# ScalarE takes every scaling of the token block's norms in an audio-tower kernel

## The edit

Before, each norm's six scalings were divided: DVE did the three tiles of chunk 0 as (x - mean) * rstd, ACT the three of chunk 1 as rstd * x + shift, with shift = -mean * rstd computed by DVE. After, ACT does all six, chunk 0 first, in the ACT form. DVE still computes shift. One semaphore, counted once per chunk, takes the place of two.

```diff
 def normed(p, norm, s, c):
-    return after(("norm", "norm_act")[c], p, 2 * norm + s + 1)
+    return after("norm", p, 4 * norm + 2 * s + c + 1)
...
 # ScalarE
 def normalise(norm, s):
     act.wait_ge(*after("shift_ready", p, 2 * norm + s + 1))
-    for j, i in enumerate(tiles_of(1)):
-        last = A(ntm[s][0:TOK, i, :], PS[0:TOK, a_bank(p, s, 1), j * D:(j + 1) * D], ACT.Identity,
-                 bias=shift[s][0:TOK, i:i + 1], scale=rstd[s][0:TOK, i:i + 1])
-    last.then_inc(sig("norm_act", p), 1)
+    for c in range(NCH):
+        for j, i in enumerate(tiles_of(c)):
+            last = A(ntm[s][0:TOK, i, :], PS[0:TOK, a_bank(p, s, c), j * D:(j + 1) * D], ACT.Identity,
+                     bias=shift[s][0:TOK, i:i + 1], scale=rstd[s][0:TOK, i:i + 1])
+        last.then_inc(sig("norm", p), 1)
...
 # VectorE
 def normalise(norm, s):
     dve.wait_ge(*after("rstd_ready", p, 2 * norm + s + 1))
     V.scalar_tensor_tensor(shift[s][0:TOK, :], mv[s][0:TOK, :, 0], -1.0, rstd[s][0:TOK, :], ALU.mult,
                            ALU.mult).then_inc(sig("shift_ready", p), 1)
-    if norm == 2:
-        dve.wait_ge(*after("h_copied", p, sc(s, 0) + 1))
-    for j, i in enumerate(tiles_of(0)):
-        last = V.tensor_scalar(ntm[s][0:TOK, i, :], PS[0:TOK, a_bank(p, s, 0), j * D:(j + 1) * D],
-                               mv[s][0:TOK, i, 0:1], rstd[s][0:TOK, i:i + 1],
-                               ALU.subtract, ALU.mult)
-    last.then_inc(sig("norm", p), 1)
```

More of the change, by code:

```diff
@@ L140 @@
     "h1_ready h2_ready r1_ready y_ready g_ready r2_ready z_ready pooled h_copied n3_ready stats var_ready "
-    "eps_added rstd_ready shift_ready norm norm_act pe_compress pe_conv pe_expand pe_t pe_back pe_ff1 pe_ff2").split()
+    "eps_added rstd_ready shift_ready norm pe_compress pe_conv pe_expand pe_t pe_back pe_ff1 pe_ff2").split()
 PER_PAIR = dict(
@@ L145 @@
     in_exp=8, in_relu=8, q_ready=4, k_ready=4, v_ready=4, ktm_ready=4, lam_exp=2, lam_step=6, lam_ready=2, log_ready=2,
-    earlier_sum=8, earlier_ready=2, cum_clipped=2, dk_ready=2, dk4_ready=2, vd_ready=2, stats=12, var_ready=6, eps_added=6, rstd_ready=6, shift_ready=6, norm=6, norm_act=6,
+    earlier_sum=8, earlier_ready=2, cum_clipped=2, dk_ready=2, dk4_ready=2, vd_ready=2, stats=12, var_ready=6, eps_added=6, rstd_ready=6, shift_ready=6, norm=12,
     pe_compress=2, pe_conv=2, pe_expand=4, pe_t=12, pe_back=12, pe_ff1=2, pe_ff2=4, pe_q=4, pe_k=4, pe_v=4, pe_tk=4,
```

## The program it belongs to

```python
h = silu(conv1d(xt, w_compress, b_compress))
h = silu(conv1d(h, w_main, b_main, padding=1))
h = conv1d(h, w_expand, b_expand)
y = layer_norm(h + identity, g_conv_norm, b_conv_norm)      # norm 0
ff = gelu(y @ w_ff1.T + b_ff1) @ w_ff2.T + b_ff2
y = layer_norm(ff + y, g_ff_norm, b_ff_norm)                # norm 1
h = max over three neighbouring tokens of y                 # pooling
... attention(_layernorm(h)) ...                            # norm 2
```

## Baseline

| what | before |
|---|---|
| median of 3 runs | 645.5 us (645.37 to 647.39) |
| profiled execution, its own time | 648.11 us |
| its span in the trace | 646.3 us |
| PE busy | 580.5 us, 90% |
| DVE busy | 481.3 us, 74% |
| ACT busy | 253.4 us, 39% |
| POOL busy | 200.1 us, 31% |
| chain that ended last | PE 65%, DVE 20%, ACT 7%, issue 3%, POOL 3% |

### One profiled run, no edit

The page is one execution under the profiler, slowest core; times in us unless marked ns, Lnnn a source line. Parts: engine busy times, 40 slices in busy tenths (PEclk is TensorE's granted clock), DMA queues, the critical chain, the costliest instruction groups (busy, mean ns, idle before and its releaser), DMA issues.

```text
span 646.3 us, 10488 instructions
## 1 busy us (share of the span) xinstructions
PE 580.5 (90%) x3728; PEld 414.6 (64%) x3728; DVE 481.3 (74%) x1616; ACT 253.4 (39%) x632; POOL 200.1 (31%) x274
## 2 busy tenths in 40 slices
PE   5758779985999999899999999898999989989994
PEld 2436465554666688667667678676567867778772
DVE  0597885659898579998986588998865397874573
ACT  1638861074525454453425443554123420235000
POOL 1541263105525040444225211445141132233000
PEclk9987869997899999999999999999799989979998
DMA  7100000000010000000000000000000000000000
GB/s 278 48 2 1 2 0 2 2 2 1 0 49 2 1 3 1 1 25 1 25 2 2 1 1 2 13 12 7 19 1 1 1 2 10 16 24 1 1 24 24
DMA packets 8152, 9.75 MB, mean 15 GB/s; under 512 B 307, under 2 KB 6309, under 8 KB 8101
## 3 DMA queue, kind: packets, MB, share of 16 engines
q1 hardware_dynamic: 8100, 9.09, 4.5%
HBM read 6.03 MB, written 3.06 MB: 14 GB/s over the span
## 4 chain that ended last, share of the span: by engine, by line
PE 65%; DVE 20%; ACT 7%; issue 3%; POOL 3%; DMA 1%; POOLq 0%; SPq 0%; ACTq 0%; DVEq 0%
PE PS L712 8%; PE PS L869 5%; PE PS L742 5%; PE PS L737 5%; PE PS L871 5%; PE PS L870 5%; PE PS L824 4%; PE PS L847 3%; PE PS L825 3%; PE PS L826 3%; PE PS L536 2%; PE PS L561 2%; PE PS L749 2%; DVE kept L1427 2%; DVE kept L1286 2%
## 5 line engine op out<-in xcount | busy, mean ns | idle before, releaser
L869 PE MATMUL PS<-w_hi,h_hi 128*125 128x512 f32 x192 | 82.5, 430 | 9.4 <-DVE acc L1427 9.2
L1427 DVE SCALAR_TENSOR_TENSOR kept<-PS,comb,kept 125x128 f32<-125x128 f32 x192 | 65.9, 343 | 18.5 <-PE PS L871 18.4
L871 PE MATMUL PS<-w_hi,h_lo 128*125 128x512 f32 x192 | 76.5, 398 | 0.0
L870 PE MATMUL PS<-w_lo,h_hi 128*125 128x512 f32 x192 | 76.2, 397 | 0.0
L1227 DVE TENSOR_TENSOR sm<-PS,weights 125x500 f32<-125x500 f32 x96 | 60.5, 672 | 18.7 <-PE PS L712 17.4
L462 POOL TENSOR_TENSOR q_own<-q,weights 128x500 f32<-128x500 f32 x48 | 51.1, 1074 | 54.6 <-PE PS L712 54.5
L824 PE MATMUL PS<-f_hi,w_hi 128*128 128x250 f32 x192 | 63.4, 330 | 3.9 <-DVE h_shared L1399 2.6
L1050 ACT ACTIVATE sil<-PS 128x250 f32<-128x250 f32 x96 | 36.1, 380 | 64.4 <-PE PS L826 63.2
L869 PEld LDWEIGHTS PS<-w_hi,h_hi 128*125 128x125 f32 x192 | 36.0, 187 | 33.8 <-DVE acc L1427 24.9
L712 PE MATMUL PS<-q_own,k 64*125 64x500 f32 x192 | 55.4, 643 | 2.1 <-POOL q_own L462 2.1
L825 PE MATMUL PS<-f_lo,w_hi 128*128 128x250 f32 x192 | 55.9, 291 | 0.0
(11 more groups left out here) (208 smaller groups left out, 1248.1 us busy)
## 6 DMA issues: line engine op xcount, KB each, us to landing
out<-kept SPq DMA_DIRECT2D x8, 312.5 KB
x<-x_cm SPq DMA_DIRECT2D x6, 375.0 KB, 3.8
kept<-wsplit SPq DMA_DIRECT2D x4, 384.0 KB, 8.8
weights<-wpack SPq DMA_DIRECT2D x1, 884.0 KB, 7.6
sm<-x_cm SPq DMA_DIRECT2D x2, 375.0 KB, 5.8
out<-kept SPq DMA_DIRECT2D x8, 61.5 KB
weights<-wpack SPq DMA_DIRECT2D x1, 456.0 KB, 3.6
q_own<-wpack SPq DMA_DIRECT2D x2, 4.5 KB
```

What stands on the lines that cost most here:

```text
L869: mm(dst, hi, part("expert_out", 0, col, col + BANK), start=hh == 0, stop=False)
L870: mm(dst, hi, part("expert_out", 1, col, col + BANK), start=False, stop=False)
L871: last = mm(dst, lo, part("expert_out", 0, col, col + BANK), start=False, stop=hh == 1)
L1427: V.scalar_tensor_tensor(dst, src, share, dst, ALU.mult, ALU.add).then_inc(S["acc"], 1)
```

## Forecast, written ahead of the run

Latency was taken to rule until about 95 us and a nearly full PE later, the time being PE's stream plus its waits: 645.5 + 7.0 - 3.0 + 0.5 = 650.0 us, range 644.5 to 655.0.

## On the chip

New time over old: 1.0237, so slower.

| | before | after |
|---|---|---|
| median | 646.4 us (4 runs, 645.37 to 649.24) | 661.3 us (4 runs, 659.53 to 665.64) |
| ratio | | 1.0237, 95% interval 1.0191 to 1.0283 |
| span of the profiled execution | 646.3 us | 660.9 us |
| PE, DVE, ACT busy | 580.5, 481.3, 253.4 us | 582.7, 460.2, 278.2 us |

The change made the kernel 2.4% slower, about 15 us; 650.0 us was forecast, in a range of 644.5 to 655.0. The work moved as expected: DVE lost 21 us and ACT gained 25. PE was busy for 2.2 us more and idle for 12.4 us more (78.2 against 65.8 us).

What follows compares the result with a forecast made beforehand.

Steps and rivals of the forecast that it cites:

- 2.5 us of net gain: Pairs 2 and 3: 3.0 us of gain from the relieved DVE, less 0.5 us of loss where ACT comes late.
- The start, 7.0 us: Until about 95 us: the norm's second half is ready about 1.05 us later, on the path; plus 7.0 us.
- The four norms near 45 us: Second norm of pair 0, first of pair 1: four ACT groups on the chain become eight; plus 3.7 us.
- The last norm of pair 0: In the start, on the path: costs 1.0 us.
- The two later ones of pair 1: In the start: about 1.3 us together, DVE's relief ahead of the value additions paying part back.
- The first norm: First norm of pair 0, at 28.55 us: costs 1.0 us.
- 3.0 us of gain: Pairs 2 and 3: twelve norm steps each take a DVE group away, DVE standing on the chain at 265.19 us.
- 0.5 us of loss where ACT comes late: Later stage, pairs 2 and 3: ACT comes late for the next unit; 0.5 us of loss.
- strongest way to faster: Start's interleaving swallows all but 2 us, relieved DVE returns 5.5 us later: 642 us; chance 0.13 of faster by over 0.3%.
- the later return of 5.5 us: Part of the way to faster: after the start, the relieved DVE returns 5.5 us.

## Looking back

### Why the prediction was wrong

The prediction said: the start costs 7.0 us, because the two halves of a norm no longer run side by side; later the relieved VectorE gives 3.0 us back and ScalarE's lateness costs 0.5; in sum 650.0 us. Measured: 661.3 us against 646.4, ratio 1.0237 (1.0191 to 1.0283). The direction was right; the forecast rise of 4.5 us is less than a third of the measured 15. The step that failed is the later stage, put at 2.5 us of net gain and measured as 4.2 us of loss, and the start was too small by 3 us.

**Main cause.** One engine doing all six tiles takes 2.10 to 2.21 us where two engines side by side took about 1.15. In the first hundred microseconds the norms stand on the chain of waits, and so does this added time; later four of the twelve norms pass on about 1 us each. The engine's order holds up what stands behind the norm by the same 1.05 us. By the starts of the same GpSimd instructions in the two traces the change is 8.7 us late at 87.5 us, 10.0 at 145 and 14.1 at 404. With the divided norm kept and only two unused activations behind it on ScalarE, 1.0 us a norm, the kernel lost 11.1 of those 14.1 us (4.5 us between 145 and 193 us, at a granted clock of 0.78 against 0.89, are taken off, as a kernel whose edit acts only behind 192 us loses 4.7 us there too), though TensorE got all tiles on time. With all six tiles on VectorE instead, ratio 1.0205 (1.0114 to 1.0296), the lateness was 7.2 us at 87.5 and, less the same 4.5 us, 14.3 at 404. So it is not a fault of ScalarE as such.

**The start, 7.0 us: the mechanism held, the size was too small.** It cost 10.0 us up to 145 us; with the change in pairs 0 and 1 alone, 10.4 us, and nothing more between 193 and 404 us. The four norms near 45 us were put at 3.7 us and cost 4.2 (+1.9 to +6.1 us), as four more ScalarE groups of 1.05 us. The last norm of pair 0 was put at 1.0: its piece on the chain grew from 0.97 us (three tiles, VectorE) to 2.21 (six, ScalarE), and between 55 and 69 us the lateness grew by 2.2. The two later ones of pair 1, put at 1.3, added 0.4 us up to 87.5 and 1.2 up to 145. What the sum left out is TensorE's clock. The first norm was put at 1.0 us and cost 1.9: 0.55 of waiting, and 1.39 because sixteen matmuls behind it took 5.15 us instead of 3.76 at a granted clock of 0.59 (mostly 1.2 GHz) where it had been 1.00 (2.4 GHz). The eight matmuls of the next feed-forward took 2.23 us instead of 1.48, and the first scores of the attention 2.03 instead of 1.15 and 1.66 instead of 1.30. These add up to 3.4 us; other matmuls ran faster than before (four of the attention's projections in 1.43 us instead of 2.39), and in all TensorE was busy for 119.5 us instead of 115.4 with the same 680 matmuls, and idle for 5.9 us more. The first norm's slow stretch goes with the late second chunk: in 33 to 37 us the granted clock was 0.59, 0.62 and 0.63 in the three kernels in which one engine does all six tiles there, and 0.94 to 1.00 in the five with the norm divided. With two unused activations in place of the change it was 1.00, and the first norm cost 0.1 us instead of 1.9.

**"3.0 us of gain" later: this step failed.** It read a piece of VectorE work on the chain at 265 us, and 9.2 us of TensorE's waits for VectorE's sums, as if VectorE limited the later stage. With chunk 0's scaling left out there altogether, the ratio was 0.9998 (0.9956 to 1.004) and the drift between 193 and 404 us 0.2 us. The wait for the sums went from 9.2 to 11.1 us with the change. The change did win 0.7 us in 262 to 300 us, but at a granted clock of 1.00 against 0.95, and with three unused activations and VectorE not relieved the same stretch won 0.6 us at 1.00; with VectorE relieved and the clock at 0.95 it won 0.3. So at most 0.3 us of gain is left of the 3.0: in the later stage VectorE was given time that it spent waiting.

**"0.5 us of loss where ACT comes late": this step failed by about a factor of eight.** TensorE is 38.4 of 40 us busy there, and the prediction took a busy TensorE for cover. But its order is fixed, and ScalarE's copy of the attention's `v` stands behind the norm. So TensorE stops anyway: steps of 0.9 to 1.05 us at the norms of 206, 232, 351 and 372 us (times of before) and one of 0.6 at 240; the other seven norms were covered. With the change in pairs 2 and 3 alone the profiled execution drifts from +0.6 to +4.8 us between 193 and 404 us, 4.2 us where 0.5 was forecast, and the ratio is 1.0122 (1.0042 to 1.0202).

**The "strongest way to faster"** let the start's interleaving swallow all but 2 us. It left 10 us of loss at 145 us, not 2, and the later return of 5.5 us did not come.

Two places of the Trainium skill bear on this. "Perfetto Trace Analysis", section "Optimization Strategy", has the reader find the gaps on the engine to be optimised, within one regime, and what blocks them. Here those gaps are TensorE's: its wait for the scalings was 9.7 us before and 15.1 after, of which 9.3 and 12.3 lie in 20 to 100 us, and after the change the engine that ends them is busy 42% of the span. "ScalarE: Activation LUTs", section "Rules for kernel authors", advises VectorE for adds and multiplications; in this fp32 norm three tiles take 0.97 us on VectorE and 1.05 on ScalarE, and the kernels with all of them on one or the other are 1.0205 and 1.0237 of the time, intervals that overlap, so no run here shows VectorE to be the better choice for them.

**What stays open.** About 3 us of the 14.1 is not shown apart: the change has it, two unused activations do not. Of it 2.3 us lie ahead of 145 us, and there the two kernels have the same added idle time on TensorE (5.9 and 6.1 us) but not the same added busy time (4.1 and 1.5 us). The first norm's 1.8 us is of it, and that one needs the late second chunk, as it came back (+1.6) with all tiles on VectorE. How much of the busy time is the clock, and how much the transposes cut into two groups of three, was not split. Nor was it shown what decides where the low clock falls elsewhere.

### What to carry to other kernels

When a step on the chain is divided between two engines, moving it all to the less busy one adds the moved part's length to the path wherever nothing covers it (here 1.05 us at every norm of a row of four in the start, and at about four of twelve later), and holds up whatever stands behind it in that engine's order; shares of busy time (39% here) say nothing of that. Price the gain on the relieved engine from a stretch where it stands on the chain for long, not from its busy share or from one piece. A nearly full TensorE with a fixed order is no sure cover for a wait: ask what stands between the producer and the place in the order that needs it.

### What was not expected of the hardware

- A short wait on TensorE cost more than itself in the thin start: at the first norm 0.55 us of waiting was followed by 1.39 us of slower matmuls, at a granted clock of 0.59 in 33 to 37 us. The three kernels with that wait had 0.59 to 0.63 there, the five without it 0.94 to 1.00.
- The same code, 147 to 193 us, ran at a granted clock of 0.89 in four of the eight traces and 0.78 in the other four, worth 4.5 to 4.7 us; one of the latter was of a kernel that had not yet differed from the kernel before:

```profile
147.00:193.00 46.00, 39.07 (x272) 26.19 (x270) 41.71 (x139) 18.71 (x36) 19.84 (x30) 0.89 0.05 18
```
```profile
147.00:193.00 46.00, 38.98 (x225) 25.76 (x228) 37.13 (x116) 17.88 (x36) 20.51 (x30) 0.78 0.03 8
```

  The first row is of the kernel before, the second of the one with VectorE relieved.
- An activation of 1 partition and 128 columns from SBUF to bf16 took 485 ns, with 0.50 us from one to the next, longer than one of 125 partitions from PSUM (457 ns, 0.35 us apart in a group). The smaller number of partitions brought no saving that shows.
- By "ScalarE: Activation LUTs" of the Trainium skill, section "What ACT_TABLE_LOAD costs", an estimate for 128 columns with two pointer operands is 186 + 107 + 2 x 93 = 479 ns, and 386 ns from one to the next. The trace has 457 ns and 0.35 us for the norm's tiles, and the measurement decides.
